# Gathers held back by planned work, and a table looked up in three of four supertiles, in an embedding tower

### Which function is being tuned?

```python
e = stack([tbl_f[ids[:, f]] for f in range(27)], axis=1)     # 2048 x 27 x 128, float32
dot = einsum('bnd,bmd->bnm', e, e)                           # 27 x 27 products per sample
z = flat[:, [i * 27 + j for j in range(1, 27) for i in range(j)]]
h = concatenate([z, dense_ctx], axis=1)                      # 351 + 16
h = maximum(h @ W_top1 + b_top1, 0.0)                        # 512
h = maximum(h @ W_top2 + b_top2, 0.0)                        # 256
y = h @ W_top3
```

### What was edited?

NHALF goes from 2 to 3, so that the 17th cold table is looked up in supertile 2 as well and gathered in supertile 3 alone. And before a group of gathers GpSimd may wait twice more: for a count of lookup chunks that TensorE has done (`onehot_used`) and for a count of product banks (`dot_done`). Both counts come from a plan in steps. It lets gathers begin back to back, three steps each, from step 9, gives TensorE's work its steps (1 per chunk, 5 per half lookup, 23 per tile), and asks before a group for all of TensorE's work that the plan has done 24 steps before that group begins.

```diff
-NHALF = 2
+NHALF = 3
...
+FIRST_CHUNK, HALF_STEPS, TILE_STEPS, FIRST_TILE, BANK_STEPS, GATHER_STEPS = 1.3, 5, 23, 12, 2, 3
+FIRST_LOOKUP, FIRST_GATHER, LANDING, LEAD = 15, 9, 5, 24
...
+def within_reach():
+    begun, landed = {}, []
+    step = FIRST_GATHER
+    for k in range(NS * ST):
+        for f in range(NC if k // ST >= NHALF else NC - 1):
+            begun.setdefault((k, f // TG), step)
+            step += GATHER_STEPS
+        landed.append(step + LANDING)
+    chunks, banks = [], []
+    step = FIRST_LOOKUP
+    for n in range(NS):
+        for c in range(NCH):
+            step += 1 if n else FIRST_CHUNK
+            chunks.append(step)
+        for t in range(ST):
+            if n < NHALF and t % 2 == 0:
+                step += HALF_STEPS
+            step = max(step, landed[ST * n + t]) + (FIRST_TILE if n == 0 and t < 2 else TILE_STEPS)
+            banks += [step - BANK_STEPS * (NB_DOT - 1 - b) for b in range(NB_DOT)]
+    return {at: [sum(done <= begin - LEAD for done in of) for of in (chunks, banks)] for at, begin in begun.items()}
...
+            reach = within_reach()
+            chunks_done = banks_done = 0
...
+                    if f % TG == 0 and reach[k, g][0] > chunks_done:
+                        chunks_done = reach[k, g][0]
+                        pool.wait_ge(onehot_used, chunks_done)
+                    if f % TG == 0 and reach[k, g][1] > banks_done:
+                        banks_done = reach[k, g][1]
+                        pool.wait_ge(dot_done, banks_done)
```

### What did one profiled run look like?

One profiled execution on the slowest core, in us unless ns is written; L12 is line 12 of the kernel. 1 busy time (PEld: TensorE's weight loads), 2 busy tenths in 40 slices (PEclk: granted clock), 3 DMA queues, 4 the chain that ended last, 5 costly groups with the idle time before them and its releaser, 6 DMA issues.

```text
span 641.0 us, 9183 instructions
## 1 busy us (share of the span) xinstructions
PE 404.4 (63%) x3768; PEld 341.8 (53%) x3768; DVE 215.7 (34%) x462; ACT 97.9 (15%) x190; POOL 260.6 (41%) x272
## 2 busy tenths in 40 slices
PE   5888315263739992819271999371808089955997
PEld 3667204152628891718161888261707078845996
DVE  6898003010109960301010797010101059801220
ACT  2442001010111210102020212010201012110322
POOL 6778763544540027363645001737273600072000
PEclk9899557585959996758685999666767579985999
DMA  8983313131414202223222230123232325010322
GB/s 224 248 213 93 82 49 69 49 81 38 97 37 91 61 13 53 55 67 62 61 62 60 49 103 8 50 44 86 39 84 45 77 34 114 9 50 23 59 48 36
DMA packets 71137, 45.23 MB, mean 71 GB/s; under 512 B 53100, under 2 KB 59628, under 8 KB 71096
## 3 DMA queue, kind: packets, MB, share of 16 engines
q1 hardware_dynamic: 60578, 25.80, 18.0%
q0 software_dynamic: 8448, 17.32, 10.7%
q10 hardware_dynamic: 2070, 1.53, 1.0%
HBM read 38.75 MB, written 5.87 MB: 70 GB/s over the span
## 4 chain that ended last, share of the span: by engine, by line
PE 54%; issue 33%; DVE 4%; another core or an unknown queue 3%; DMA 3%; SPq 1%; ACT 1%; ACTq 0%
PE ps_hot L710 12%; PE ps_hot L664 10%; PE ps_hot L666 9%; PE ps_h L723 6%; PE ps_dot L710 6%; PE ps_tr L692 5%; PE ps_h L745 3%; DVE onehot L478 3%; DMA dots<-in_tbl 2%; PE ps_h L766 2%; PE ps_hot L681 1%; PE ps_hot L682 1%; DVE table_lo L444 1%; DMA dots_scratch<-dots 1%
## 5 line engine op out<-in xcount | busy, mean ns | idle before, releaser
L434 POOL DMA_INDIRECT rows<-in_tbl,cold_ids x264 | 259.7, 984 | 320.6 <-PE ps_tr L692 237.9
L710 PE MATMUL ps_hot<-eT 128*54 128x54 f32 x1024 | 77.2, 261 | 214.7 <-issue 195.3
L710 PEld LDWEIGHTS ps_hot<-eT 128*54 128x54 f32 x1024 | 59.1, 171 | 232.5 <-issue 211.9
L478 DVE TENSOR_SCALAR onehot<-hot_ids,row_number 125x512 fp32r<-125x512 int32 x336 | 146.8, 485 | 4.7 <-PE ps_hot L666 2.6
L664 PE MATMUL ps_hot<-onehot,table_hi 125*128 125x512 f32 x336 | 134.2, 399 | 14.8 <-DVE onehot L478 10.9
L666 PE MATMUL ps_hot<-onehot,table_lo 125*128 125x512 f32 x336 | 132.9, 396 | 0.0
L231 DVE COPY dots<-ps_hot 128x432 f32<-128x432 f32 x16 | 9.7, 608 | 238.3 <-remote 131.7
L664 PEld LDWEIGHTS ps_hot<-onehot,table_hi 125*128 125x128 f32 x336 | 64.2, 191 | 33.1 <-issue 17.6
L666 PEld LDWEIGHTS ps_hot<-onehot,table_lo 125*128 125x128 f32 x336 | 64.2, 191 | 13.1
L494 DVE COPY eT<-ps_tr 128x512 f32<-128x512 f32 (+1 forms) x36 | 23.3, 648 | 111.6 <-remote 56.4
L723 PE MATMUL ps_h<-zT,w 128*128 128x128 f32 x360 | 50.6, 281 | 0.0
(11 more groups left out here) (39 smaller groups left out, 140.0 us busy)
## 6 DMA issues: line engine op xcount, KB each, us to landing
hot_ids<-in_hot_ids SPq DMA_DIRECT2D x40, 256.0 KB
dots_scratch<-dots SPq DMA_DIRECT2D x62, 87.8 KB
rows<-in_tbl,cold_ids POOLq DMA_INDIRECT x264
zT<-dots_scratch SPq DMA_DIRECT2D x47, 58.5 KB
w<-in_tbl SPq DMA_DIRECT2D x3, 448.0 KB
dots<-in_tbl SPq DMA_DIRECT2D x2, 560.0 KB
dots<-in_tbl SPq DMA_DIRECT2D x2, 448.0 KB
w<-in_tbl SPq DMA_DIRECT2D x1, 560.0 KB
```

The costliest lines, as they stand in the source:

```text
L434: pool.indirect_dma_start(out=rows[k % NR][:, f, :], out_offset=None, in_=x["cold"][f][:, :], in_offset=bass.IndirectOffsetOnAxis(ap=cold_ ...
L478: dve.tensor_scalar(onehot[:, c % NO, :], hot_ids[h % NI][0:CR, :], row, None, ALU.is_equal).then_inc(onehot_ready, 1)
L710: last = pe.matmul(banks[k][SC * c:SC * c + WN, WN * g:WN * g + WN], e.rearrange("d a b -> d (a b)"), e.rearrange("d a b -> d b a"), start ...
```

### What were the times without the change?

| | us |
|---|---|
| median of three runs | 646.14 |
| lowest and highest | 642.51, 646.27 |
| the profiled execution's own time | 642.85 |
| its span, first to last instruction | 641.0 |

### What happened to the run time?

The edit saved 20.5% of the run time.

| | before | after |
|---|---|---|
| median, us | 645.14 | 516.6 |
| lowest and highest, us | 642.51, 646.27 | 509.75, 531.28 |
| runs | 4 | 4 |
| the profiled execution's own time, and span | 642.85, 641.0 | 531.28, 529.2 |

The changed kernel takes 0.7952 of the time before (95% interval 0.7861 to 0.8042); this ratio is of fast executions alone, for the changed kernel 509.75 and 515.64 us, and the profiled execution is a slow one, the longest of the four. The time falls by more than the forecast of 561 had it, and lies inside the range of 485 to 625.

A forecast was written before the change was run, and what follows sets the result against it. The prediction took the bound to be gathers in flight stopping TensorE in the tile stages. From 642.85 us it summed -92 (fewer gathers), -1 and +6 (third lookup), +3 (lookups) and +2 (landings) to 561 us, range 485 to 625.

The forecast's parts named there:

- The bound: Tile stages: gathers in flight nearly stop TensorE; 228 gathers outside the lookups at 1.15 us cost 262 of 641 us.
- The count: Gathers moved beside the lookups of supertiles 1 to 3: 76, leaving 148 outside instead of 228, 80 fewer.
- The price in shorter bursts: Tile stages: each gather still costs 1.15 us in groups of four or eight, so 80 fewer give -92 us.
- the step's own bounds: Price of a gather in a group of four: 0.45 us at the low end, 2.0 us with no free start.
- the free start: Tile 12: TensorE ran on for 6.1 us behind a burst's first gather before it stopped.
- the first rival: Tile stages: short bursts are nearly free, 0.5 us per gather, giving 465 us; chance 0.16.
- Lookups beside gathers: Lookups of three supertiles: VectorE's one-hots slow slightly, +1 us each, +3 us in all; high end +36 us.
- The third lookup: Supertile 2's 11th table: two half lookups add 6 us; a transpose group less gives -1; four gathers fewer, counted elsewhere.
- Landings: Rows that land late for their transposes: +2 us allowed, +12 at the high end.
- What the profile after would show: Lookups of 40 to 43 us with about 24 gathers, tiles 4 to 11 near 20 us, issue idle about 110 us.
- Stalled lookups: Gathers stall lookups as much as tiles (646 us; 0.08 together with non-binding gates) or more (692 us; 0.06).
- Gates that don't bind: Row buffers come free later than the plan has it anyway: 646 us; 0.08 together with equally stalled lookups.

The follow-up runs named there:

- e4: Kernel before, with rows gathered for the first three tiles only and reused by every later tile: 385.03 us, 0.5997 of before.
- e5: Kernel before, with each gather from tile 3 on replaced by GpSimd's plain load of 128 consecutive rows, same bytes and queue: 390.54 us.
- e7: Kernel before, with 52 extra useless compares on VectorE in each of tiles 0 to 12: 665.46 us.
- e9: Kernel before, still with indexed gathers, but from tile 3 on their indices are 0 to 127, consecutive rows: 647.0 us.
- e1: Changed kernel with NHALF back at 2, so the gates without the third lookup: 517.65 us, 0.8069 of before.
- e2: Kernel before with NHALF = 3, so the third lookup without the gates: 644.62 us, 1.0034 of before.
- e3: Changed kernel run again without edit, which gave its second profile: 520.65 us, 0.809 of before.
- e8: Changed kernel, with VectorE writing one one-hot per table instead of 8 or 10 in supertiles 1 to 3: 507.68 us.
- e11: Changed kernel with LEAD, the steps by which planned work must be done before a group begins, 16 instead of 24: 532.62 us, 0.822 of before.
- e12: Changed kernel with LEAD, the steps by which planned work must be done before a group begins, 32 instead of 24: 513.61 us, 0.7983 of before.

### Why was the prediction right, and where its sizes were off?

**The bound** held. The interference is real and it is all that the gates work on: 258 us go with 216 gathers (e4), 249 with the same traffic in plain form (e5), none with a busy VectorE or straight rows (e7, e9).

**The count** nearly held. Beside lookups I had 24, 24 and 24 to 25 gathers and slips to 76; the trace has 25, 25 and 27, by their start. Outside lookups I had 148. In the profile after, 28 gathers were issued before tile 0, so 260 - 28 - 77 = 155, some of them in half lookups; in the second profile, with 38 before tile 0, it is 145.

**The price in shorter bursts** is the term that was mis-sized. The step took 1.15 us for every gather, "the only price of a group that a whole tile shows". For tiles 4 to 14 the windows give 298.3 us before with 152 gathers, 117.4 in e4 with none, 202.6 after with 90: 1.19 each before, 0.95 after, and 0.89 in the second profile. Most of the reason is in the step's own bounds. It worked the free start and the late recovery out for a group of four, and against the first rival it noted that groups go out as eight, but it didn't work out the eight: first to last issue 8.75 us, 8.75 + 4.1 - 6.1 = 6.75 us, 0.84 each. (By 6.8 us of free start, as its row has it, 6.05 us and 0.76.) It also took the free start for a time, 6.1 us after any first gather; beside product passes it is 1.8 us. In tile 5 after, the stop goes from 226.96 to 233.44, 6.5 us with four single passes in it, of the 7.7 by which the tile is longer than the 10.5 of e4; the rest goes with the clock, 0.81 over the tile. A gather's price is not a constant: in tiles with five it is 0.34 (e1's tile 10) to 0.57 (tile 14 after), in the changed kernel's tiles with eight 0.8 to 1.0, in tiles with seventeen before 1.14 to 1.24. The tile stages gave 131.4 us (147.8 in the second profile) where I had 92. Of the 131.4, 71 gathers fewer (226 from the start of tile 0 before, 155 after) at 1.19 are 84, and the rest is the lower price.

**Lookups beside gathers** were mis-sized the other way: +1 us per stretch was forecast, +4.6 to +7.4 measured, 17.3 us for 77 gathers, 0.22 each. The one-hot itself was right (492 ns forecast as 493). What I missed are small stops: in the first of these stretches VectorE waits 5.8 us and TensorE 3.7 us before its table_hi matmuls. The earlier trace rows had a sign of it. 28 chunks took 16.0 us there, where 84 chunks in 39 us make it 13.0; I put the difference on the table splits and took a gather at no stall. The high end I had, +36, was far off.

**The third lookup**: +6 for two half lookups; the half lookups together take 15.6 us instead of 10.3, so +5.3 (21.4 us in the second profile, where two of the six take 4.2 and 6.8 us). That its sum is near nothing holds (e2; e1 beside e3).

**Landings**, +2: the profile shows no wait for rows, and the term can't be told from the stops. **What the profile after would show**: GpSimd's waits, the head of supertile 2 and tiles 4 to 11 (17.7 to 21.9) came as forecast; the lookup stretches came out a little over 40 to 43; the issue idle fell to 66.2 instead of 110, again the price.

Cut into these stages, the profiled execution adds up: 641.0 - 131.4 + 17.3 + 5.3 - 3.1 (the first lookups, 58.7 to 55.6) = 529.1, span 529.2.

**The rivals.** Stalled lookups fell: 0.22 is far from 1.15. Gates that don't bind fell. The first rival had the mechanism right: a free start does come back, though its length differs. Its price of 0.5 us fits tiles with five gathers (0.34 to 0.57), but most bursts here are of eight, and a four beside product passes costs 0.7 each, so its 465 us were far off.

**The rule of the Trainium skill** that I set against the trace ("SBUF — State Buffer", section "SBUF: two separate sides": a DMA and a compute instruction can't slow each other) fits e5, where 17 plain loads per tile leave TensorE at the 10.6 us that e4 shows without any, and fails for gathers in e9, 30.5 us for the same rows and bytes. The section's lock of GpSimd by VectorE, read as strictly as the prediction read it, would have sent the gathers out of the lookups; 25 to 28 went out in each, at 1075 and 1053 ns mean in the first two, against 955 with VectorE nearly idle (e8, the first stretch).

### What carries over to other kernels?

A resource that no row names can still be priced: take two stages with the same work, one with and one without the suspect, and read the price at several burst lengths before you multiply it. Work that disturbs the tensor engine in one stage and hardly in another is worth holding back with a gate on a counter that exists already, in short bursts, and at a place where the engine runs on for long behind the first of them: here four gathers at the head of a tile made no gap, and four beside product passes made 2.7 to 2.9 us of gaps. And a total that moves by the right mechanism can hide two errors of size that partly cancel: check the terms, not the sum.

### What did the runs show of the hardware that I had not expected?

- An indexed DMA issued by GpSimd stops TensorE in fp32 tile work (1.19 us for each of 216), a plain one of the same bytes on the same queue doesn't (10.6 us tiles with 17 of them), and scattered rows are not the reason (30.5 us with straight ones). Why it does so is open; that lookups are spared is open too.
- TensorE runs on behind a burst's first gather and recovers behind the issue of the last: after 6.8 us and 4.1 us with 17 gathers (tile 12 before), 6.0 and 3.8 with 8 (tile 5 after), 5.7 and 2.4 with 8 (e11's tile 14). Beside product passes it runs on for 1.8 us alone. The count of passes until the first gap varies less, 43 to 67 in these tiles.
- A burst of four at the head of a tile made no gap (tiles 13 and 14 after, tile 10 of e1), also 3.4 us behind the last gather before it. In the second half of a tile it made some: 2.9 and 2.7 us at 463.46 and 480.59 in the changed kernel, 9.0 and 6.2 us behind the last one before, and in e12's tile 5, at 222.76, gaps of some 0.4 us from 224.4 on.
- An indexed DMA keeps GpSimd for 0.94 us and then 0.30 us, a plain one for 0.55 us on average (e5, 216 loads).
- A lookup matmul of 128 columns took 0.212 us, with the granted clock at 0.50 (1.2 GHz) through 142 us in which TensorE was busy all the time; one of 512 columns took 0.227 us at 1.00 (2.4 GHz). Cut into quarters, the lookups took 3.7 times as long. I had expected a full clock for a full engine.
